# Batches written out, six projections in steps 0 to 2, the output projection in the transposes' banks, and the last batch normalised and quantised in quarters by VectorE

### Which function is being tuned?

```python
def _L1_attn_ref(x, Q, K, V, W):
    ...
    q = jnp.einsum('qdh,bcd->bhcq', Q, x) * sq
    k = jnp.einsum('qdh,bcd->bhcq', K, x) * sq
    v = jnp.einsum('vdh,bcd->bhcv', V, x) * sv
    att = jnp.einsum('bhcq,bhCq->bhcC', q, k) / d_query
    att = jnp.where(causal, att, -jnp.inf)
    p = jax.nn.softmax(att, axis=-1)
    y = jnp.einsum('bhcC,bhCv->bhcv', p, v)
    z = jnp.einsum('dvh,bhcv->bcd', W, y) * (math.sqrt(d_embed / d_value) / num_heads)
    return z
...
def fp4_linear(x, w):
    xq = fp4_quant_dequant(x)
    wq = fp4_quant_dequant(w)
    return jnp.einsum('bsk,nk->bsn', xq, wq)
gate = fp4_linear(x, w_gate)
y = fp4_linear(x, w_up)
h = jax.nn.silu(gate) * y
return fp4_linear(h, w_down)
...
h = _layernorm(x, axis=-1) * (1 + ca) + sa
x = x + ga * _L1_attn_ref(h, L1_attn_Q, L1_attn_K, L1_attn_V, L1_attn_W)
h = _layernorm(x, axis=-1) * (1 + cb) + sb
x = x + gb * _L1_ffn_ref(h, L1_ffn_w_gate, L1_ffn_w_up, L1_ffn_w_down)
```

### Which lines change?

- All four batches of attention are written out; the loop over batches 1 and 2 is gone. The loop over pairs within a batch stays.
- The sixth projection (second group of v) moves from step 3 to step 2. The transposed inverses of the pair before move from bank 3 to the last quarter of bank 7, after the up projection, and ScalarE takes them at the beginning of step 3.
- z is made in banks 4 and 5 instead of 0 and 1. The last tile's hidden transposes and down projection follow z instead of standing between its pairs. The next batch's first scores no longer wait for z's update; its first transposes do.
- VectorE takes the statistics of batches 0 to 2 in steps 0 and 1 of the next batch's first pair instead of ahead of it.
- For batch 3, VectorE takes the statistics and normalises (GpSimd gives only the reciprocal deviations), quantises the hidden rows in four quarters of two tiles instead of two halves, and updates and stores in pieces of 4, 2 and 2 tiles.

```diff
@@ -487,7 +487,7 @@
-        def update_group(dve, sg, frm, n, b, g, layer, row, last=False):
+        def add_group(dve, sg, frm, n, b, g, layer, row):
@@ -496,8 +496,9 @@
             apart(dve)
-            if last:
-                return
+        def measure_group(dve, sg, n, b, g):
             for k in range(GT):
@@ -507,6 +508,11 @@
+        def update_group(dve, sg, frm, n, b, g, layer, row):
+            add_group(dve, sg, frm, n, b, g, layer, row)
+            measure_group(dve, sg, n, b, g)
@@ -537,7 +543,7 @@
-        AHEAD = {0: (0, 1), 1: (2, 3), 2: (4,), 3: (5,)}
+        AHEAD = {0: (0, 1), 1: (2, 3), 2: (4, 5)}
         AHEAD_BANKS = (1, 3)
@@ -554,15 +560,16 @@
         NORM_BANKS = (7, 0)
+        LAST_UPDATES = ((0, GT), (GT, 2), (GT + 2, 2))
         FFN_BANK = 7
-        WEIGHT_BANKS = (4, 5, 7)
+        DOWN_BANKS = (7, 7, 0, 7)
+        WEIGHT_BANKS = (0, 1, 7)
+        Z_BANKS = (4, 5)
...
-            attention_batch(0, True, 1)
-            with eng.Fori(1, B - 1) as b:
-                attention_batch(b, False, b + 1)
-            attention_batch(B - 1, False, None)
+            for b in range(B):
+                attention_batch(b, b == 0, b + 1 if b + 1 < B else None)
...
@@ -821,10 +828,17 @@
             feed_rows(0)
-            with pool.Fori(1, B) as b:
+            with pool.Fori(1, B - 1) as b:
                 scale_values(b)
...
                 feed_rows(b)
+            scale_values(B - 1)
+            for g in range(NG):
+                cols = slice(TB * (B - 1) + GT * g, TB * (B - 1) + GT * (g + 1))
+                pool.wait_ge(stats_ready, 4 * B + g)
+                pool.tensor_tensor(rstd[:, cols], meanvar[:, cols, 1], eps[:, 0:GT], ALU.add).then_inc(var_ready, 1)
+                pool.wait_ge(var_ready, 4 * B + g)
+                pool.tensor_tensor(rstd[:, cols], rstd[:, cols], minus_half[:, 0:GT], ALU.pow).then_inc(rstd_ready, 1)
@@ -960,6 +974,8 @@
                     for step in range(TB):
+                        if prev and step == 3:
+                            take_inverses(n - 1, FFN_BANK)
                         if step:
@@ -978,8 +994,6 @@
                                     take_projection(act, n + 1, 1 - parity, m, AHEAD_BANKS[m % 2])
-                        if prev and step == 2:
-                            take_inverses(n - 1, AHEAD_BANKS[1])
                         if step == GT + 1:
@@ -1001,7 +1015,7 @@
                     act.wait_ge(a["bc_out"], ONE + 16 * n)
-                    act.activation(inv_T[0:2 * TB, :], bank(frm)[0:2 * TB, 0:P], ACT.Copy).then_inc(a["inv_sb"], 1)
+                    act.activation(inv_T[0:2 * TB, :], bank(frm)[0:2 * TB, 3 * P:4 * P], ACT.Copy).then_inc(a["inv_sb"], 1)
...
@@ -1072,10 +1086,12 @@
             gate_tanh(0, 0, (2, 3))
+            take_hidden((0, 1))
             gate_tanh(0, 1, (0, 1))
-            take_hidden(0, 0)
+            take_hidden((2, 3))
             gate_tanh(0, 1, (2, 3))
-            take_hidden(0, 1)
+            take_hidden((4, 5))
+            take_hidden((6, 7))
@@ -1336,20 +1352,15 @@
                         pe.wait_ge(a["max"], ONE + 2 * TB * (n - 1))
-                    if m == 5:
-                        pe.wait_ge(a["inv_sb"], ONE + n - 1)
                     project(n, turn, parity, m, AHEAD_BANKS[m % 2])
...
                     pe.wait_ge(a["inv"], ONE + n + 1)
-                    pe.transpose(bank(to)[0:2 * TB, 0:P], inv_den, ident).then_inc(a["inv_T"], 1)
+                    pe.transpose(bank(to)[0:2 * TB, 3 * P:4 * P], inv_den, ident).then_inc(a["inv_T"], 1)
...
-                    if i == 0 and not prev:
-                        pe.wait_ge(a["delta"], ONE + NG * b)
                     if i % GT == 0:
@@ -1358,11 +1369,8 @@
                             pe.wait_ge(a["max"], ONE + 2 * TB * n + 2 * (i - 1) + hh + 1)
-                        if i == GT and hh == 0:
-                            if next_turn is not None:
-                                pe.wait_ge(a["v_sb"], ONE + 2 * n + 4)
-                            else:
-                                pe.wait_ge(a["inv_sb"], ONE + n)
+                        if i == GT and hh == 0 and next_turn is not None:
+                            pe.wait_ge(a["v_sb"], ONE + 2 * n + 4)
                         for at in range(0, (i + 1) * P, GW):
@@ -1398,6 +1406,8 @@
                             pe.wait_ge(a["t1_sb"], ONE + COPIES * n - 1)
+                        elif hh == 0 and i == 0:
+                            pe.wait_ge(a["delta"], ONE + NG * b)
                         elif hh == 0 and 0 < i <= GT and q == 0:
@@ -1424,10 +1434,6 @@
                                 project_next(n + 1, AP // 2 * b + next_turn, 1 - parity, m)
-                        if prev and step == 2:
-                            if next_turn is not None:
-                                pe.wait_ge(a["k_sb"], ONE + 2 * n + 4)
-                            turn_inverses(n - 1, AHEAD_BANKS[1])
                         if tile is not None and not first:
@@ -1436,6 +1442,9 @@
                                 up_tile(m)
+                        if prev and step == 2:
+                            turn_inverses(n - 1, FFN_BANK)
+                        if tile is not None and not first:
                             if step == 6:
@@ -1500,10 +1509,14 @@
                 pe.wait_ge(a["inv_sb"], ONE + AP * b + AP)
+                if next_b is not None:
+                    for name in ("q_sb", "k_sb", "v_sb"):
+                        pe.wait_ge(a[name], ONE + 2 * AP * next_b + 2)
+                else:
+                    pe.wait_ge(a["t0_sb"], ONE + COPIES * AP * (b + 1))
+                    pe.wait_ge(a["t1_sb"], ONE + COPIES * AP * (b + 1))
                 if not first:
                     m = TB * b - 1
-                    if next_b is not None:
-                        pe.wait_ge(a["v_sb"], ONE + 2 * AP * next_b + 2)
                     turn_rows_tile(m)
@@ -1511,20 +1524,16 @@
                             up_tile(m)
-                        if p == 6:
-                            turn_hidden_tile(m)
-                        if p == 7:
-                            down_tile(m)
                     pe.wait_ge(a["scaled"], ONE + 4 * AP * b + 4 * p + 4)
                     for t in range(TB):
-                        last = pe.matmul(bank(t // GT)[:, t % GT * P:(t % GT + 1) * P], yT[:, p, t * P:(t + 1) * P], w_z[:, p, :],
+                        last = pe.matmul(bank(Z_BANKS[t // GT])[:, t % GT * P:(t % GT + 1) * P], yT[:, p, t * P:(t + 1) * P], w_z[:, p, :],
                                          start=(p == 0 and t % GT == 0), stop=(p == AP - 1), skip_group_check=True)
...
                             last.then_inc(a["z"], 1)
+                if not first:
+                    turn_hidden_tile(m)
+                    down_tile(m)
                 if first:
-                    pe.wait_ge(a["v_sb"], ONE + 2 * AP * next_b + 2)
-                    pe.wait_ge(a["q_sb"], ONE + 2 * AP * next_b + 2)
-                    pe.wait_ge(a["k_sb"], ONE + 2 * AP * next_b + 2)
                     pe.wait_ge(f["wq"], ONE + 1)
@@ -1559,35 +1568,37 @@
-            def down(b, g):
-                n = NG * b + g
-                pe.wait_ge(f["hidden_q"], ONE + n + 1)
-                for k in range(GT + 1):
-                    if k < GT:
-                        pe.wait_ge(f["h_sb"], ONE + 2 * freed(TB * b, GT * g + k, 2))
-                        for c in range(3):
-                            last = pe.transpose(bank(5 + k % 2)[0:FC[c], c * P:(c + 1) * P],
-                                                f_quant[:, g, k * FI + c * P:k * FI + c * P + FC[c]], ident)
-                        last.then_inc(f["hT"], 1)
-                    if k >= 1:
-                        if k == 1:
-                            pe.wait_ge(f["delta"], ONE + n)
-                        pe.wait_ge(f["h_sb"], ONE + 2 * (TB * b + GT * g + k - 1) + 2)
-                        for c in range(3):
-                            last = pe.matmul(bank(7)[:, (k - 1) * P:k * P], f_quantT[0:FC[c], (k - 1) % 2, c, :], downT[0:FC[c], c, :],
-                                             start=(c == 0), stop=(c == 2))
-                        last.then_inc(f["out"], 1)
+            def down(half):
+                pe.wait_ge(f["hidden_q"], ONE + half + 1)
+                if half == 3:
+                    pe.wait_ge(f["delta"], ONE + 1)
+                for t in (2 * half, 2 * half + 1):
+                    g, k = t // GT, t % GT
+                    pe.wait_ge(f["h_sb"], ONE + 2 * freed(0, t, 2))
+                    for c in range(3):
+                        last = pe.transpose(bank(5 + k % 2)[0:FC[c], c * P:(c + 1) * P],
+                                            f_quant[:, g, k * FI + c * P:k * FI + c * P + FC[c]], ident)
+                    last.then_inc(f["hT"], 1)
+                for t in (2 * half, 2 * half + 1):
+                    g, k = t // GT, t % GT
```

(104 more changed lines are left out.)

### What did one profiled run look like?

The page is one execution under the profiler, slowest core; times in us unless marked ns, Lnnn a source line. Parts: engine busy times, 40 slices in busy tenths (PEclk is TensorE's granted clock), DMA queues, the critical chain, the costliest instruction groups (busy, mean ns, idle before and its releaser), DMA issues.

```text
span 2095.2 us, 42191 instructions
## 1 busy us (share of the span) xinstructions
PE 1838.8 (88%) x13137; PEld 1109.9 (53%) x13137; DVE 1295.7 (62%) x3135; ACT 1067.1 (51%) x2212; POOL 293.6 (14%) x347
## 2 busy tenths in 40 slices
PE   6888742899999899999999999899999999999954
PEld 3555421122222466666666666666666666666643
DVE  5777698234334455555767767467667656776756
ACT  2333211788878455555455555256555535555511
POOL 3444422100000001010201001110010020100120
PEclk9999865899999999999999999999999999999977
DMA  3000079889985101011001001000010100100100
GB/s 109 1 0 0 5 118 159 108 97 112 112 102 60 33 15 28 14 28 25 5 18 26 14 15 29 27 15 15 15 28 14 26 15 15 29 14 14 29 21 10
DMA packets 79138, 79.68 MB, mean 38 GB/s; under 512 B 5928, under 2 KB 59692, under 8 KB 78877
## 3 DMA queue, kind: packets, MB, share of 16 engines
q1 hardware_dynamic: 79005, 78.09, 23.3%
HBM read 70.06 MB, written 7.60 MB: 37 GB/s over the span
## 4 chain that ended last, share of the span: by engine, by line
PE 70%; issue 12%; DVE 9%; ACT 3%; POOL 2%; DMA 2%; DVEq 1%; SPq 1%; ACTq 0%; POOLq 0%; PEldq 0%
PE banks L1368 15%; PE banks L1406 14%; PE banks L1384 13%; PE banks L1235 5%; PE banks L1325 5%; PE banks L1244 5%; PE banks L1328 3%; PE banks L1520 3%; ACT arena L931 2%; DMA parts_dram<-arena 1%; PE banks L1267 1%; DVE arena L553 1%; PE banks L1479 1%; POOL arena L774 1%; DVE arena L533 1%
## 5 line engine op out<-in xcount | busy, mean ns | idle before, releaser
L1780 DVE CUSTOM_DVE_ANT_0 arena<-banks,mod_rows 128x640 f32<-128x640 f32 (+7 forms) x512 | 369.7, 756 | 209.9 <-PE banks L1368 164.2
L973 ACT ACTIVATE arena<-arena 128x640 f32<-128x640 f32 (+7 forms) x512 | 392.4, 770 | 118.3 <-DVE arena L1780 115.9
L1368 PE MATMUL banks<-arena 64*128 64x512 f32 (+3 forms) x1536 | 346.3, 518 | 45.9 <-DVE arena L553 24.3
L1406 PE MATMUL banks<-const,arena 128*128 128x128 f32 x2304 | 363.7, 285 | 2.0 <-ACT arena L973 0.9
L531 ACT ACTIVATE arena<-banks 128x512 f32<-128x512 f32 (+3 forms) x384 | 174.4, 489 | 337.3 <-PE banks L1406 337.3
L1406 PEld LDWEIGHTS banks<-const,arena 128*128 128x128 f32 x2304 | 245.9, 141 | 159.3 <-issue 136.4
L1384 PE MATMUL banks<-arena 128*64 128x128 f32 x4608 | 309.1, 279 | 4.0 <-DVE arena L533 3.8
L931 ACT ACTIVATE arena<-banks 128x1024 f32<-128x1024 f32 x256 | 248.1, 1021 | 53.9 <-PE banks L1235 50.6
L1384 PEld LDWEIGHTS banks<-arena 128*64 128x64 f32 x4608 | 247.5, 137 | 45.9 <-issue 43.5
L533 DVE COPY arena<-banks 128x512 f32<-128x512 f32 (+3 forms) x384 | 202.0, 554 | 98.8 <-PE banks L1406 95.9
L1368 PEld LDWEIGHTS banks<-arena 64*128 64x128 f32 x1536 | 156.8, 186 | 183.0 <-issue 130.5
(11 more groups left out here) (189 smaller groups left out, 2023.7 us busy)
## 6 DMA issues: line engine op xcount, KB each, us to landing
arena<-wT_dram SPq DMA_DIRECT2D x128, 256.0 KB, 18.2
mod_rows<-inv_dram SPq DMA_DIRECT2D x64, 256.0 KB, 4.1
arena<-in_qkv SPq DMA_DIRECT2D x34, 192.0 KB, 4.0
arena<-parts_dram SPq DMA_DIRECT2D x48, 128.0 KB, 5.5
parts_dram<-arena SPq DMA_DIRECT2D x8, 384.0 KB, 8.7
x<-in_x SPq DMA_DIRECT2D x4, 512.0 KB, 8.8
wT_dram<-arena SPq DMA_DIRECT2D x8, 256.0 KB, 4.7
arena<-in_r_const SPq DMA_DIRECT2D x1, 1536.0 KB, 6.5
```

What stands on the lines that cost most here:

```text
L973: act.activation(row, row, ACT.Exp, bias=neg_max[:, u:u + 1], scale=-1.0, accum_out=denom[:, parity, u:u + 1]).then_inc(a["exp"], 1)
L1368: last = pe.matmul(bank(2 * hh + at // GW)[:, 0:w], q_pair[head, parity, i * P:(i + 1) * P], k_pair[head, parity, at:at + w], start=True, ...
L1406: last = pe.transpose(bank(turn_bank(i, hh, q))[:, kk % GT * P:(kk % GT + 1) * P], probs[:, 2 * (i % 2) + hh, kk * P:(kk + 1) * P], ident)
L1780: dve.tensor_tensor_reduce(out=probs[:, 2 * (step % 2) + hh, 0:w], in0=banks[:, 2 * hh:2 * hh + 2, :].rearrange("p n t -> p (n t)")[:, 0:w ...
```

### How fast was the old version?

| | before |
|---|---|
| median of 3 runs | 2098.35 us |
| the profiled execution | 2096.96 us, span 2095.2 us |
| TensorE matmul busy | 1838.8 us, 88% |
| VectorE busy | 1295.7 us, 62% |
| ScalarE busy | 1067.1 us, 51% |
| GpSimd busy | 293.6 us, 14% |
| chain that ended last | PE 70%, issue 12%, DVE 9%, ACT 3% |
| VectorE copy of a projection, L553, 128x512 | 690 ns, x96 |
| granted TensorE clock in the span's last fortieth | 0.7 |

### What happened to the run time?

Faster: a run takes 0.95% less time than it did.

| | time, median | runs | against before, 95% interval |
|---|---|---|---|
| before | 2097.99 us | 2095.67 to 2100.14, 4 runs | |
| changed | 2078.82 us | 2073.42 to 2080.88, 4 runs | 0.9905 [0.9892, 0.9918] |

The change makes the kernel 19.2 us faster, 0.95%. The forecast was 2068 us, 30 us faster; its range of 2058 to 2082 us holds the result. The profiled execution took 2080.88 us, its span is 2079.1 us; it is the slowest of the four, and the spans of the two traces differ by 16.1 us, 3 us less than the medians.

What follows compares the result with a forecast made beforehand. TensorE's instruction order was taken to bound the attention stage and VectorE the last batch's feed-forward part. Gains of 15.5 (tail), 11 (batch boundaries) and 4 us (pairs), about 30 us, gave 2068 us, range 2058 to 2082 us.

Steps and rivals of the forecast that it cites:

- the batch boundaries: Between batches: next scores no longer wait for z's update, only additions precede VectorE's first maximum; 11 us gained in all.
- the pairs: Within attention pairs: the wait for the sixth projection's copy, 18.2 us in 21 pairs, goes; net gain about 4 us.
- the tail: Last batch's end: earlier gating, hidden rows in quarters, fewer tiles left to project; end moves by about 15.5 us.
- written-out batches: All batches of attention: writing them out as such was said to bring little.
- the stall of the up projection: Step 2: it waits for the gate product behind VectorE's copy, about 1.45 us per pair; net cost 0.25 us in 18 pairs.
- the 3.25 us of issue ahead of the first maximum: Batch boundary: VectorE's first maximum, at 1355.79, stood behind both groups' statistics and this issue; 5 to 6 us earlier expected.
- The pieces that the prediction names: Tail: last quantised part near 2073 against 2084.24 us, then projecting two tiles instead of four, 6 instead of 8.5 us.
- The gated products: Tail: with VectorE alone normalising and quantising, about 16 us from about 2023, they start near 2039.3, 5.5 us earlier.
- a quarter of the hidden rows: Tail, last batch: each of four quarters on VectorE takes about 8.1 us.
- The work after the last quarter: Tail: only two tiles instead of four must still be projected, 6 instead of 8.5 us.

### Why was the prediction right in direction and range, and wrong in how it got there?

The forecast of 2068 us added three gains: 15.5 us at the end of the program, 11 us at the batch boundaries, 4 us in the pairs. The sum of 30 us came out as 19.2 us, because the third is a loss of 11 us and the first too large by 4, while the second is 8 us larger than forecast.

**The main cause of the measured 19.2 us.** It is the batch boundaries and the tail, less a loss in the pairs. Two parts were put into the kernel before. With only the last batch's part (VectorE normalises and quantises, hidden rows in quarters) it took 2086.6 us, 11.4 us less. With only z in other banks, the statistics postponed and the batches written out, it took 2080.6 us, 18.9 us less. These make 30.3 us if they add up, which no run with both and without the rest shows. The whole change brings 19.2, so the rest of it, six projections in steps 0 to 2 and the inverses in bank 7, costs 11.1 us by that sum. The changed kernel with the sixth projection alone put back took 2077.2 us, so 9.5 us of the 11.1 stand with the inverses' place and 1.6 with the projection's. The traces' stretches from the first scores to the last z say 19.2 us less for the boundary with the written-out batches, 9.6 us more for the inverses' place and 4.7 us more for the sixth projection; the last need not agree with 1.6, since each stretch is that of one execution, and the changed kernel's executions spread over 7.5 us.

**The clock's share.** TensorE's granted clock stood at the lower of its two levels (a granted share of 0.50, 1.2 instead of 2.4 GHz) for 17.1 us of the attention in the trace of the kernel before, 17.1 in that of the changed kernel, and never in that with only the boundary's part and the written-out batches. So up to 8.5 us of those two parts' gain, estimated as half of 17.1, came through the clock, and in the whole change the falls are back. The prediction has no term for it.

**The pairs: the step that failed.** The prediction said that the stall of the up projection behind the copy of the sixth projection would cost a pair 0.25 us in net. The mechanism was there and its size nearly right: 1.21 us of wait against 1.45 forecast, and steps 2 and 3 together went from 8.28 to 8.52 us, 0.24 more. Unpriced were steps 4 and 5, 0.16 and 0.56 us longer, so that a pair lost 0.96 us and not 0.25, and the eighth pairs, 3.1 and 3.4 us longer. The prediction does not mention the inverses' new bank and so put it at nothing. Of the 0.72 us in steps 4 and 5, 0.28 came with the inverses' place and 0.28 with the projection's; the other 0.16 also stand in every kernel that has only the boundary's part or the written-out batches, and no run explains them. By the traces, the inverses, about 1 us later in the pair, move GpSimd's scaling of y to a later operation of VectorE's quantisation (0.75 instead of 0.34 us for the same 128x352 operation), and in the third batch's eighth pair wholly onto its normalisation (2.71 instead of 1.60 us); there TensorE waited 1.64 us, its clock fell to the lower level and 8 score matmuls took 4.16 instead of 2.64 us. That the loss belongs to the inverses' place is shown only by comparing kernels that also differ in the last batch's code; no run moved the inverses alone. That the collision is how it arises is read from the traces and was not tested by itself, and in the changed kernel it lengthens the three operations by 0.2 us in sum, less than steps 4 and 5 lost.

**The stall was real money all the same.** It looked cheap because it was weighed against the wait that it replaced. With VectorE's gate product moved ahead of the copy, and nothing else changed, the kernel took 2052.65 us, 26.2 us less than the changed kernel, and 24.5 us less than with the projection put back (2077.2 us). The move of the projection was sound; the order of two statements on another engine undid it.

**The boundaries: under-sized.** 11 us were forecast and 18.9 measured, written-out batches included. The prediction reckoned with the 3.25 us of issue ahead of the first maximum, which stood only where the batch loop returned, and its 11 us are about three times the 4 us net that it read off that one boundary. And it called written-out batches worth little. Alone they are (2100.7 against 2099.5 us), but the boundary's part alone was slower than before, 2104.6 against 2098.0 us, with returns of the pair loop at 5.1 us of issue instead of 3.1 and 27.3 us at the lower clock instead of 17.1. Only both together gave the gain. The clock's falls stood in the trace of the kernel before; the returns' cost could not be read there, since it lies in where the instructions come to stand.

**The tail: right, over-sized.** The pieces that the prediction names make 13.7 us (11.2 to the last quantised part, 2.5 after it), not the 15.5 it added up. Measured from the last z matmul to the end it was 10.8 us. The gated products began 22.7 us after z's end, against 26.7 before and 21.3 forecast, and a quarter of the hidden rows took 8.7 instead of 8.1 us: a 704-wide operation takes 0.89 us against 1.62 for 1408 wide, more than half. The work after the last quarter became 2.8 us shorter, 5.4 instead of 8.2 to the last addition, where 2.5 were forecast.

So the direction was well founded, and that the range held is in part luck: an unforeseen loss of 11 us (with 4 us of gain expected there) and 4 us missing in the tail were partly made up by 8 us more at the boundaries.

### What carries over to other kernels?

When work moves to an earlier slot, read the order of statements on the engine that takes its result: whatever that engine owes to others in the same slot should be issued ahead of the wait on the moved work. One such swap was worth more here (26 us) than the whole change. Moving a small operation also moves everything that it releases; look at which engine's work will now lie beside which. And test parts in pairs before discarding one: a part that was neutral alone and one that was harmful alone gave 18.9 us together. Read the granted clock of both traces as well: two kernels can differ by some microseconds in it alone.

### What did the runs show of the hardware that was not expected?

- A loop's return on VectorE cost 0.5 to 5.4 us of issue with the same operations around it. It was 3.1 us in the second and third batch of the kernel before, 5.1 us with the boundary's part added, and 0.5 us in the third batch of the kernel with that part and the batches written out. The sum over attention ranged from 13.9 to 24.9 us.
- TensorE's clock fell to the lower level after a stretch in which it was busy 4.49 us of 6, its longest wait 1.64 us. The granted clock was 0.64 and 0.51 in the next two stretches of 4 us and 1.00 after them. The Trainium skill, "TensorE: Matmul & The Clock Gate", section "What's actually happening", names the same two levels, 1.2 and 2.4 GHz, and lays the lower one to inactivity; here the engine had been at work for most of the time ahead of the fall. With the boundary's part alone, the clock fell within 3 us of each of four loop returns at which VectorE had stood 5.1 to 5.3 us.
- Two of VectorE's 128x352 operations, with one tensor as their input, took 0.34 us alone and 0.75 us beside GpSimd's 0.8 us multiplications, in every kernel of this case.
